# Attention scores as three fp32r products from split queries and keys, and a cross aggregate in fp32

### Which function is being tuned?

```python
# x [2,256,128], ctx [2,512,128]; 16 heads of 64
proj = einsum('bpv,havn->bhapn', layernorm(x), w_qkv)
scores = einsum('bhqn,bhkn->bhqk', q, k) / sqrt(64)
x = x + (softmax(scores) @ v, heads concatenated) @ w_o
# cross attention on X = layernorm(x), C = ctx
sim = sigmoid(beta + alpha * einsum('bkd,btd->bkt', C, X))
mask = one_hot(argmax(sim, axis=1), K, axis=1)
agg = einsum('bkt,btd->bkd', sim * mask, X) + C
out_k = agg / (sum(mask, axis=-1) + 1)
x = x + X + einsum('bkt,bkd->btd', sim, out_k)
# then eight experts of 128 -> 512 -> 128, weighted by a router's top two, added to x
```

### What does the change do?

Queries and keys of step 0 stay in fp32. From step 1 on they are kept as two fp32r tiles, a rounded part and the rest. The rounding is a ScalarE activation (VectorE for step 1), the rest a VectorE subtraction, both from the projection's bank. The scores are then three products (rounded by rounded, rounded by rest, rest by rounded). VectorE's reciprocal for the second head is moved ahead of the copy. In the cross attention the weighted tokens are no longer split: the mask and the tokens are fp32, and one fp32 product takes the place of two fp32r ones.

```diff
@@ -75,7 +75,10 @@
         xTlo = sb("xTlo", [P, T], F32R)
 
         v = sb("v", [P, TT, H * N])
-        qk = sb("qk", [P, NQK, 2 * S])
+
+        qk = sb("qk", [P, 2 * S])
+        qkhi = sb("qkhi", [P, NQK, 2 * S], F32R)
+        qklo = sb("qklo", [P, NQK, 2 * S], F32R)
         nmax = sb("nmax", [P, UNITS, QT])
         den = sb("den", [P, UNITS, QT])
         rden = sb("rden", [P, UNITS, QT])
@@ -88,12 +91,10 @@
         top8 = sb("top8", [P, TT, 8])
         idx8 = sb("idx8", [P, TT, 8], U32)
         idxf = sb("idxf", [P, TT])
-        mask = sb("mask", [P, QT, K], F32R)
+        mask = sb("mask", [P, QT, K])
         smax = sb("smax", [P, TT])
-        xm = sb("xm", [P, QT, D])
-
-        xmhi = sb("xmhi", [P, QT, D + 2], F32R)
-        xmlo = sb("xmlo", [P, QT, D], F32R)
+
+        xm = sb("xm", [P, QT, D + 2])
         cnt1 = sb("cnt1", [P, B, KT])
         rcnt = sb("rcnt", [P, B, KT])
         outk = sb("outk", [P, KT, D])
@@ -382,6 +384,12 @@
                                                 bias=nmax[:, u, t:t + 1], accum_out=den[:, u, t:t + 1])
                 last.then_inc(exp_ready, 1)
 
+            def round_qk(s):
+                act.wait_ge(proj_psum, s + 1)
+                if s >= NQK:
+                    act.wait_ge(scores_ready, 2 * (s - NQK) + 2)
+                nc.scalar.activation(qkhi[:, s % NQK], proj_bank(s)[:, :], ACT.Copy).then_inc(qkhi_ready, 1)
+
             def copy_turned(u):
                 act.wait_ge(pT_psum, u + 1)
                 if u >= NPT:
@@ -456,6 +464,8 @@
                     router_tanh(0)
                 if i < STEPS:
                     exponentials(2 * i + 1)
+                if i + 2 < STEPS:
+                    round_qk(i + 2)
                 if i >= 1:
                     copy_turned(2 * i - 1)
                 if i == 15:
@@ -536,16 +546,20 @@
 
             def scores(s):
 
+
                 pe.wait_ge(qk_ready, s + 1)
                 if s >= 1:
                     pe.wait_ge(exp_ready, 2 * s - 1)
+                parts = [(qkhi[:, s % NQK], qkhi[:, s % NQK]), (qkhi[:, s % NQK], qklo[:, s % NQK]),
+                         (qklo[:, s % NQK], qkhi[:, s % NQK])] if s else [(qk, qk)]
                 for t in range(QT):
-                    for hh in range(2):
-                        u, r = 2 * s + hh, slice(hh * N, (hh + 1) * N)
-                        last = nc.tensor.matmul(bank_scores[u % NS][:, t * S:(t + 1) * S], qk[r, s % NQK, t * P:(t + 1) * P],
-                                                qk[r, s % NQK, S:2 * S], start=True, stop=True)
-                        if t == QT - 1:
-                            last.then_inc(scores_ready, 1)
+                    for k, (q_part, k_part) in enumerate(parts):
+                        for hh in range(2):
+                            u, r = 2 * s + hh, slice(hh * N, (hh + 1) * N)
+                            last = nc.tensor.matmul(bank_scores[u % NS][:, t * S:(t + 1) * S], q_part[r, t * P:(t + 1) * P],
+                                                    k_part[r, S:2 * S], start=(k == 0), stop=(k == len(parts) - 1))
+                            if t == QT - 1 and k == len(parts) - 1:
+                                last.then_inc(scores_ready, 1)
 
             def turn(u):
                 pe.wait_ge(probs_ready, u + 1)
@@ -635,8 +649,8 @@
                     at = i * (D + 2)
                     for g in range(QT):
                         m = mask[:, g, c * P:(c + 1) * P]
-                        nc.tensor.matmul(bank_cross[c2][:, at:at + D + 2], m, xmhi[:, g], start=(g == 0), stop=False)
-                        last = nc.tensor.matmul(bank_cross[c2][:, at:at + D], m, xmlo[:, g], start=False, stop=(g == QT - 1))
+                        last = nc.tensor.matmul(bank_cross[c2][:, at:at + D + 2], m, xm[:, g], start=(g == 0),
+                                                stop=(g == QT - 1))
                     if i == 1:
                         last.then_inc(agg_psum, 1)
 
@@ -847,10 +861,17 @@
                                             ALU.subtract, ALU.mult).then_inc(norm_ready, 1)
 
             def copy_qk(s):
-                dve.wait_ge(proj_psum, s + 1)
-                if s >= NQK:
-                    dve.wait_ge(scores_ready, 2 * (s - NQK) + 2)
-                nc.vector.tensor_copy(qk[:, s % NQK], proj_bank(s)[:, :]).then_inc(qk_ready, 1)
+
+                if s == 0:
+                    dve.wait_ge(proj_psum, 1)
+                    nc.vector.tensor_copy(qk[:, :], proj_bank(0)[:, :]).then_inc(qk_ready, 1)
+                    return
+                if s == 1:
+                    dve.wait_ge(proj_psum, 2)
+                    nc.vector.tensor_copy(qkhi[:, 1], proj_bank(1)[:, :]).then_inc(qkhi_ready, 1)
+                dve.wait_ge(qkhi_ready, s)
+                nc.vector.tensor_tensor(qklo[:, s % NQK], proj_bank(s)[:, :], qkhi[:, s % NQK].bitcast(F32), ALU.subtract)\
+                    .then_inc(qk_ready, 1)
 
             def copy_v(n):
                 dve.wait_ge(v_psum, n + 1)
@@ -900,10 +921,8 @@
                 after(step_of["similarity", t])
                 if t >= QT:
                     dve.wait_ge(agg_psum, 2)
-                s = done(nc.vector.tensor_scalar(xm[:, g], xn[:, t], smax[:, t:t + 1], -1.0, ALU.mult, ALU.mult))
-                after(s)
-                after(done(nc.vector.tensor_copy(xmhi[:, g, 0:D], xm[:, g])))
-                nc.vector.tensor_tensor(xmlo[:, g], xm[:, g], xmhi[:, g, 0:D].bitcast(F32), ALU.subtract).then_inc(xm_ready, 1)
+                nc.vector.tensor_scalar(xm[:, g, 0:D], xn[:, t], smax[:, t:t + 1], -1.0, ALU.mult, ALU.mult)\
+                    .then_inc(xm_ready, 1)
 
             def context_rows(b):
                 if b:
@@ -1017,7 +1036,7 @@
             copy_qk(1)
             layernorm_apply(1, xr, xn)
             dve.wait_ge(const_ready, 2)
-            nc.vector.tensor_copy(xmhi[:, :, D:D + 2], ones[:, :].unsqueeze(1).to_broadcast([P, QT, 2])).then_inc(ones_ready, 1)
+            nc.vector.tensor_copy(xm[:, :, D:D + 2], ones[:, :].unsqueeze(1).to_broadcast([P, QT, 2])).then_inc(ones_ready, 1)
 
             for i in range(STEPS + 2):
                 if i == 7:
@@ -1057,14 +1076,14 @@
                     copy_v(i + 2)
                 if i in (6, 7):
                     copy_context(i - 6)
+                if i < STEPS:
+                    reciprocal(2 * i + 1)
                 if i + 2 < STEPS:
                     copy_qk(i + 2)
                 if i == 0:
                     copy_v(2)
                 if i == 12:
                     weight_token(0)
-                if i < STEPS:
-                    reciprocal(2 * i + 1)
                 if i == 9:
                     residual(0)
                 if i == 11:
```

More of the change, by code:

```diff
@@ L175, in decoder_layer @@
         qk_ready = sem("qk_ready")
+        qkhi_ready = sem("qkhi_ready")
         scores_ready = sem("scores_ready")
```

### What does the profiler show before the change?

The page is one execution under the profiler, slowest core; times in us unless marked ns, Lnnn a source line. Parts: engine busy times, 40 slices in busy tenths (PEclk is TensorE's granted clock), DMA queues, the critical chain, the costliest instruction groups (busy, mean ns, idle before and its releaser), DMA issues.

```text
span 158.8 us, 3245 instructions
## 1 busy us (share of the span) xinstructions
PE 154.0 (97%) x1127; PEld 125.5 (79%) x1127; DVE 87.7 (55%) x268; ACT 87.4 (55%) x246; POOL 62.0 (39%) x110
## 2 busy tenths in 40 slices
PE   6899999999999999999999999999999999999994
PEld 6755666666678777566687988889999999999993
DVE  1478667667774377489777364519644535241113
ACT  3017767655666267866745649485733543435530
POOL 1536977878874264565924400134600100000000
DMA  4999422299000000000000000000000001000001
GB/s 116 232 258 349 109 70 66 42 274 284 5 0 0 4 0 0 0 0 4 2 0 0 4 2 0 4 0 0 0 4 0 0 4 33 0 0 6 0 0 33
DMA packets 15503, 7.57 MB, mean 48 GB/s; under 512 B 7256, under 2 KB 14464, under 8 KB 15488
## 3 DMA queue, kind: packets, MB, share of 16 engines
q1 hardware_dynamic: 15216, 7.24, 17.7%
q10 hardware_dynamic: 272, 0.13, 0.3%
HBM read 7.11 MB, written 0.26 MB: 46 GB/s over the span
## 4 chain that ended last, share of the span: by engine, by line
PE 93%; DMA 2%; DVE 1%; ACT 1%; issue 1%; POOL 0%; ACTq 0%; POOLq 0%
PE bank L712 18%; PE bank L545 11%; PE bank L560 11%; PE bank L574 10%; PE bank L533 8%; PE bank L692 5%; PE bank L694 5%; PE bank L693 5%; PE bank L590 4%; PE bank L515 4%; PE bank L616 2%; PE bank L625 2%; PE bank L648 2%; DMA xr<-x 2%; PE bank L638 1%; PE bank L639 1%
## 5 line engine op out<-in xcount | busy, mean ns | idle before, releaser
L381 ACT ACTIVATE probs<-bank,nmax 128x256 f32<-128x256 f32 x64 | 29.8, 476 | 21.4 <-DVE nmax L862 21.4
L293 POOL TENSOR_SCALAR probs<-probs,rden 128x256 f32<-128x256 f32 x64 | 29.8, 478 | 26.6 <-DVE rden L867 26.6
L431 ACT ACTIVATE hid<-bank,b1s 128x256 f32<-128x256 f32 x64 | 25.1, 476 | 19.0 <-PE bank L694 19.0
L712 PE MATMUL bank<-w,hid 128*128 128x128 f32 x256 | 31.2, 276 | 0.0
L712 PEld LDWEIGHTS bank<-w,hid 128*128 128x128 f32 x256 | 29.9, 192 | 0.7 <-issue 0.5
L862 DVE TENSOR_REDUCE nmax<-bank 128x2 f32<-128x512 f32 x32 | 20.6, 685 | 9.5 <-PE bank L545 9.4
L389 ACT ACTIVATE probsT<-bank 128x512 f32<-128x512 f32 x32 | 19.1, 596 | 10.4 <-PE bank L560 10.4
L1007 DVE SCALAR_TENSOR_TENSOR xr<-bank,wgt,xr 128x128 f32<-128x128 f32 x32 | 9.8, 346 | 21.2 <-PE bank L712 21.1
L560 PEld LDWEIGHTS bank<-ident,probs 128*128 128x128 f32 x128 | 14.5, 142 | 8.1 <-issue 5.8
L560 PE MATMUL bank<-ident,probs 128*128 128x128 f32 x128 | 20.1, 280 | 0.4 <-ACT probsT L389 0.2
L692 PE MATMUL bank<-xThi,w1hi 128*128 128x256 f32 x64 | 19.7, 307 | 0.0
(11 more groups left out here) (98 smaller groups left out, 214.5 us busy)
## 6 DMA issues: line engine op xcount, KB each, us to landing
w1raw<-L_ffn_W SPq DMA_DIRECT2D x8, 256.0 KB, 3.7
w<-L_ffn_W SPq DMA_DIRECT2D x8, 256.0 KB, 5.1
wqkv<-L_attn_w_qkv SPq DMA_DIRECT2D x4, 256.0 KB, 4.7
wqkv<-L_attn_w_qkv SPq DMA_DIRECT2D x4, 128.0 KB, 3.9
ctx_sb<-ctx SPq DMA_DIRECT2D x1, 512.0 KB, 5.1
wo<-L_attn_w_o SPq DMA_DIRECT2D x1, 512.0 KB, 5.9
out<-xr SPq DMA_DIRECT2D x4, 64.0 KB, 1.5
xr<-x ACTq DMA_DIRECT2D x1, 128.0 KB, 3.1
```

The costliest lines, as they stand in the source:

```text
L293: last = nc.gpsimd.tensor_scalar(probs[:, u % NP, t], probs[:, u % NP, t], rden[:, u, t:t + 1], 1.0, ALU.mult, ALU.mult)
L381: last = nc.scalar.activation(probs[:, u % NP, t], bank_scores[u % NS][:, t * S:(t + 1) * S], ACT.Exp, bias=nmax[:, u, t:t + 1], accum_out ...
L431: last = nc.scalar.activation(hid[:, p % NHID, i], bank_hidden[p % 4][:, i * S:(i + 1) * S], ACT.Gelu, bias=b1s[:, c:c + 1])
L712: last = nc.tensor.matmul(expert_bank(n, g)[:, g * P:(g + 1) * P], hid[:, (2 * n + c // 2) % NHID, c % 2, g * P:(g + 1) * P], w2[:, e, c], ...
```

### What were the times without the change?

| | |
|---|---|
| median of three runs | 160.59 us (160.43 to 160.74) |
| profiled execution, time | 160.63 us |
| profiled execution, span | 158.8 us |
| PE busy | 154.0 us, 97% of the span |
| PEld (weight loads) busy | 125.5 us, 79% |
| VectorE busy | 87.7 us, 55% |
| ScalarE busy | 87.4 us, 55% |
| GpSimd busy | 62.0 us, 39% |
| PE's share of the chain that ended last | 93% |
| granted TensorE clock | 1.0 throughout |

### Faster or slower?

Run time went up by 2.8%.

The changed kernel took 164.81 us (median of four runs, 164.35 to 166.36), the kernel before 160.51 us beside it: a ratio of 1.0284, 95% interval 1.0254 to 1.0314. It is 4.3 us slower. The profiled execution has a span of 163.0 us, against 158.8.

A forecast was written before the change was run, and what follows sets the result against it. The prediction took TensorE to set the pace in the attention loop, its matmul groups running without a gap. It summed 2.4 - 0.8 - 0.3, about 1.3 us faster, to 159.3 us, between 157.2 and 163.8 us.

The forecast's parts named there:

- The products pair, and a step's scores take 0.9 us instead of 1.06: Attention scores on TensorE: six pairs at 0.12 us plus 0.2, 0.16 less per step, 2.4 us over fifteen steps.
- the sum: Whole kernel: 2.4 - 0.8 - 0.3, about 1.3 us faster.
- The strongest way to the other side: TensorE scores: twelve unpaired products, about 1.5 us a step, 167 us, or 164 at half penalty; slower overall: 0.32.
- ScalarE's rounding and VectorE's subtraction cancel the gain in about five steps with little other matmul work and cost 0.8 us: Attention loop: added passes delay attend matmuls and row maxima, cancelling the gain in about five steps; 0.8 us lost.
- 0.3 us of start-up for VectorE's second pass: Loop start: VectorE does two passes instead of one before the second pair, about 0.3 us lost.
- The cross aggregate is near nothing: Cross attention: the aggregate keeps 32 matmul records of about the same pace, near nothing.

The follow-up runs named there:

- the products alone: Kernel before with three fp32r score products of the rounded part with itself, VectorE rounding in one pass, no rest parts, fp32 cross aggregate: 158.43 us against 160.67, ratio 0.9867.

### Why was the prediction wrong?

The main cause of the measured 4.3 us is an order of work across two engines, not the price of any operation. ScalarE rounds behind the second exponentials of a step; VectorE, in order, waits for it, subtracts, and only then takes the row maxima that ScalarE needs for its next exponentials. With that chain put into the kernel before and every product left as it was, the time was 166.77 us against 160.67, ratio 1.0421. With the whole change kept but both passes given to VectorE, free of ScalarE, it was 160.35 us, ratio 0.9983. The prediction allowed 1.1 us for everything that the passes on the two engines cost. Against the kernel with the cheaper products alone the change lost 6.4 us: by the traces 2.35 between the scores of steps 1 and 3, 1.3 between those of 8 and 9, and 2.65 between those of 9 and 15.

- **The products pair, and a step's scores take 0.9 us instead of 1.06.** Right. They took 0.91 us, and with the products alone the kernel took 158.43 us, 2.2 less than before, where the sum had 2.4. The strongest way to the other side, twelve products that do not pair and cost 6.6 us, did not happen. The time went to the other side for another reason.
- **ScalarE's rounding and VectorE's subtraction cancel the gain in about five steps with little other matmul work and cost 0.8 us.** This step failed in its size. It laid the added passes beside one step of a steady loop and asked how late each ended. In that steady stretch the gain in fact stayed whole, 0.16 us a step from step 3 to 8. The loss came where VectorE has more to do between the subtraction and the row maxima, which the step did not count: from the scores of step 11 to those of step 14 the changed kernel fell 1.8 us behind the kernel before, with a residual sum and a layer norm's statistics (1.3 us between subtraction and row maxima), the search for the largest similarities (1.6 us) and the weighted tokens (0.2 us) in the loop.
- **0.3 us of start-up for VectorE's second pass.** This failed most. Between the scores of steps 1 and 3 the loss was 2.05 us. The pass itself is 0.7 us, but the larger part is that VectorE's work on step 2, which before began at 13.04, soon after its projection, now starts at 15.50, behind step 0's second exponentials and the rounding, and a copy of values stands between it and the row maxima. These began at 16.70 instead of 14.72. There was no finished step in hand to hide it.
- **Not foreseen: an encounter of VectorE with GpSimd.** The shift in time brought a two-element VectorE operation to 44.02, beside a 1.27 us GpSimd operation, and it took 1.33 us instead of 0.16. Moved behind the row maxima, the two operations took their usual time, and the span fell from 163.0 to 161.7 us.
- **The cross aggregate is near nothing.** Right for TensorE. But with the split put back the span was 0.9 us longer, as two VectorE passes were then in the loop. The times of the two kernels do not tell them apart.

How the 6.4 us between the change (164.81) and the products alone (158.43) split: with ScalarE's rounding and the reciprocal's new place, but no subtraction and VectorE waiting for no rounding, the kernel took 160.04 us. So at most 1.6 us are ScalarE's passes ahead of the copy of the turned probabilities. In that kernel the reciprocal, put ahead of a copy of values, itself held the row maxima back by about 0.3 us at one place in the trace. The other 4.8 came with VectorE's subtraction behind the rounding, 1.2 of them by the encounter with GpSimd. In the change itself the reciprocal's place held back nothing: ahead of each of the 14 subtractions VectorE had finished it and stood another 0.32 us or longer waiting for the rounding. No kernel with only the reciprocal moved was run.

### What carries over to other kernels?

Splitting an operation between two engines makes each wait in the other's order of work. Before pricing the passes, write down the loop that the new wait closes (here exponentials, rounding, subtraction, whatever else VectorE has in line, row maxima, exponentials) and add up its pieces in the first steps and in each step with extra work, not only in a steady one. If one engine has room, both passes there can take more of its busy time and still cost less: with 6.7 us more on VectorE and 6.3 less on ScalarE the kernel was 4.5 us faster. A gain on the busiest engine counts only in the steps in which that engine sets the pace: the products gave 0.16 us a step between the scores of steps 3 and 8, and next to nothing between those of steps 10 and 13.

### What did the runs show of the hardware?

- Six pairs of fp32r products of 64 rows and 256 columns went at 0.12 us a pair, two weight loads included, and took 0.91 us in the chain of waits; the four pairs of fp32 records went in 1.06 us, 0.15 more than all six.
- A VectorE operation on 128x2 elements in SBUF took 1.33 us beside a 1.27 us GpSimd subtraction with SBUF operands, in three kernels of this study alike (1.33, 1.34 and 1.33 us). Row maxima over PSUM beside the same operation took their usual 1.29 us for two, in the kernel before and with the small operations moved behind them. The Trainium skill ("SBUF — State Buffer", Who interferes with whom) says that VectorE and GpSimd share a port pair that one instruction holds to its end, and that an operation like the small one can ask for it while a reduction never does. The traces agree: the small operation ended within 0.03 us of GpSimd's, and the reduction was not slowed. That the ports are the reason no trace shows: the small operation's record begins 0.03 us ahead of GpSimd's, so the order of issue is open, and the reduction read PSUM.
